# Expert results kept as rounded upper half and rest, transposed back by pairs of one-pass matmuls with an identity

## The chip, the core and the metric

The program runs on one core of one Trainium2 chip. The core has a matrix engine (TensorE: PE in the profile, its weight loads are listed apart as PEld), a vector engine (DVE), a scalar engine (ACT), a general engine (GpSimd, POOL) and a queue for transfers (SP). The metric is the device time of one execution in microseconds. Kernels are compared by the median of several runs.

## The reference

A patch embedding, an attention layer with two softmaxes per head, and a mixture of eight experts of which each of the 1024 tokens takes two. Only the last part matters here; 269 slots (`cap`) per expert, model width 256, hidden width 1024:

```python
probs = softmax(xf @ Wg); topv, topi = top_k(probs, K)
...
expert_in = buf[:e * cap].reshape(e, cap, d)
h = gelu(jnp.einsum('ecd,edh->ech', expert_in, W1) + b1[:, None, :])
y = jnp.einsum('ech,ehd->ecd', h, W2) + b2[:, None, :]
...
out = (gathered * w).reshape(n, K, d).sum(axis=1).reshape(b, s, d)
```

## The kernel before, in words

The first 160 us are the embedding, the attention and the routing, in eight groups of 128 tokens; tokens are scattered to their expert slots in a DRAM buffer. Then the eight experts run one after the other on PE. No scheduler orders the work: each engine's program is written out by hand and waits on semaphores.

For expert `e` PE runs `first_layer(e)` (eight hidden blocks `j`, six matmuls each, lines 992 to 994), `slots_across(e + 1)` (the next expert's tokens transposed, lines 961 and 964) and `second_layer(e)` (two output halves `c`, 24 matmuls each, lines 1009 to 1011). Between `j` = 3 and `j` = 4 of `first_layer(e)` stands `slot_rows(e - 1)`, the way back of the expert before. The last expert's `slot_rows(7)` comes after everything else. All layer matmuls are of kind float32r ("one pass"): each operand is kept as a rounded upper half (`w_hi`, `x_hi`, `hid_hi`) and the rest (`w_lo`, `x_lo`, `hid_lo`), and three products (hi hi, hi lo, lo hi) are accumulated. Their moving operand has 270 columns, 269 slots and one of padding (`NS` = 270, `CAP` = 269).

The second layer gives `y` transposed: 128 of the 256 features in the partitions, slots along the columns, in `bank[4]` and `bank[5]`. Then:

- DVE, `bias_out(e)`, line 721, waits for `l2_done` and writes `yT` = result + b2 to SBUF in float32, one instruction for each half, then `yt_ready`;
- PE, `slot_rows(e)`, lines 973 and 977, waits for `yt_ready` and transposes `yT` to rows of slots: two transposes for the 13 slots left over beyond 256 (`y_rest`), four for the 256 (`y_whole`). A transpose is a matmul in transpose mode with the data as stationary operand and `ident` (float32) as moving operand;
- ACT, `rows_out(e)`, lines 518 and 521, inside `gelu(e + 1)` after `j` = 4, multiplies the rows by the gate weights into `yr`;
- POOL, `add_rows(e)`, line 394, adds the rows to the output in DRAM with three indirect transfers; it waits for `yr_ready`, for `back_ready` (token numbers, DVE line 746, written after `split_hid(e + 1)`) and for the landing of the expert's before.

ACT's order for one expert is: eight gelus (line 528) with four roundings of the next first-layer weights (line 418) between them, `slots_out(e + 1)`, four roundings of the next second-layer weights (line 510). DVE's order is: `split_hid(e)` (two instructions for each `j`, lines 771 and 773), `tokens_of_slots(e - 1)`, `split_slots(e + 1)`, `weights_of_slots(e + 1)`, `split_second(e + 1)` (line 761), `bias_out(e)`. At the start of the program DVE fills `neglam` (line 600) and then `wgc` (line 604), after the constants that POOL makes.

Of the kernel before, what the change touches and what calls it, by code (L numbers as in the profile page):

```python
# [7 lines left out]
F32R = mybir.dt.float32r  # L8
U32 = mybir.dt.uint32
ALU = mybir.AluOpType  # L10
ACT = mybir.ActivationFunctionType
AX = mybir.AxisListType

P = 128
# [5 lines left out]
D = 256  # L20
DC = D // P
# [11 lines left out]
CAP = int(math.ceil(N * K / E * 1.05))  # L33
SLOTS = E * CAP
NS = CAP + CAP % 2
SP2 = CAP // P
ST = CAP - SP2 * P
# [4 lines left out]
TURNS = SP2 + 1  # L42
# [7 lines left out]
def vit_tower(nc, xh, wt, tok_b, wq, wk, wv, wo, lam, gamma, beta, wg, w1, b1, w2, b2, out):  # L50
    ctx = ExitStack()
    with ctx:
        def sb(name, shape, dt=F32):
            return ctx.enter_context(nc.sbuf_tensor(name, shape, dt))

        def sem(name):
            return ctx.enter_context(nc.semaphore(name))
# [8 lines left out]
        b2_sb = sb("b2_sb", [P, E, DC])  # L66
        rows = sb("rows", [P, 3, D])
        ident = sb("ident", [P, P])
        same = sb("same", [P, GI, S])
        upper = sb("upper", [P, P])  # L70
        ones = sb("ones", [P, P])
# [44 lines left out]
        def sbf(name, shape, dt=F32):  # L116
# [39 lines left out]
        choice = sb("choice", [P, 2, TURNS])  # L156
        weigh = sb("weigh", [P, 2, TURNS])
        back = sb("back", [P, 2, TURNS], U32)
        yT = sb("yT", [P, 2, DC, CAP])
        yr = sb("yr", [P, 2, TURNS, D])  # L160

        psum = ctx.enter_context(nc.psum_tensor("psum", [P, 8, 512], F32))
        bank = [psum[:, i, :] for i in range(8)]
# [3 lines left out]
        xt_whole = bank[6].rearrange("p (c s) -> p c s", c=DC)  # L167
        xt_rest = bank[3][:, 0:DC * ST].rearrange("p (c s) -> p c s", c=DC)
        y_whole = bank[6].rearrange("p (t d) -> p t d", t=SP2)
        y_rest = bank[3][0:ST, D:2 * D]  # L170

        x_in = [sem(f"x_in{g}") for g in range(G)]
        wt_in, rows_in, lam_in, wk_in, wq_in, wv_in, wo_in, small_in = (sem(n) for n in (
# [22 lines left out]
                             "x2t_ready", "lg_done", "ld_ready", "le_ready"))  # L196
        sel_ready, cum_done, cum_read, send_ready, prev_ready, wg_sum, wg_ready = (sem(n) for n in (
            "sel_ready", "cum_done", "cum_read", "send_ready", "prev_ready", "wg_sum", "wg_ready"))
        sent = [sem(f"sent{i}") for i in range(2)]

        meta_ready, w_half, w_ready, back_ready = (sem(n) for n in ("meta_ready", "w_half", "w_ready", "back_ready"))
        w1_rounded, w1_split, w2_rounded, w2_split, padded, x_rounded, h_rounded, h_split = (sem(n) for n in (
            "w1_rounded", "w1_split", "w2_rounded", "w2_split", "padded", "x_rounded", "h_rounded", "h_split"))
        xt_done, x_ready, l1_done, h_done, l2_done, yt_ready, yr_done, yr_ready = (
            sem(n) for n in ("xt_done", "x_ready", "l1_done", "h_done", "l2_done", "yt_ready", "yr_done", "yr_ready"))
        base_done, added = sem("base_done"), sem("added")

        block = ctx.enter_context(nc.Block())
# [197 lines left out]
        def _(act):  # L406
# [97 lines left out]
            def round_second(e):  # L504
                act.wait_ge(w2_in[e % 2], 16 * (e // 2 + 1))
                if e >= 2:
                    act.wait_ge(l2_done, (e - 1) * DC)
                for q in range(WQ):
                    c = slice(q * W2C, (q + 1) * W2C)
                    act.activation(w2_hi[:, e % 2, c], w2_sb[:, e % 2, c], ACT.Copy).then_inc(w2_rounded, 1)  # L510

            def rows_out(e):
                r = e % 2
                act.wait_ge(w_ready, e + 1)
                if e >= 2:
                    act.wait_ge(added, 16 * TURNS * (e - 1))
                act.wait_ge(yr_done, e * 2 + 1)
                act.activation(yr[0:ST, r, SP2, :], y_rest, ACT.Copy, scale=weigh[0:ST, r, SP2:TURNS]).then_inc(yr_ready, 1)
                act.wait_ge(yr_done, e * 2 + 2)
                for t in range(SP2):  # L520
                    ins = act.activation(yr[:, r, t, :], y_whole[:, t, :], ACT.Copy, scale=weigh[:, r, t:t + 1])
                ins.then_inc(yr_ready, 1)

            def gelu(e):
                for j in range(HC):
                    h = ring[j % 4][:, 0:NS]
                    act.wait_ge(l1_done, e * HC + j + 1)
                    act.activation(h, h, ACT.Gelu_apprx_tanh, bias=b1_sb[:, e, j:j + 1]).then_inc(h_done, 1)  # L528
                    if e + 1 < E and j in (0, 2, 6, 7):
                        round_first(e + 1, (0, 2, 6, 7).index(j))  # L530
                    if e >= 1 and j == 4:
                        rows_out(e - 1)

            def slots_out(e):
                act.wait_ge(xt_done, (e + 1) * 2)
                if e >= 2:
                    act.wait_ge(l1_done, (e - 1) * HC)
                act.activation(x_hi[:, e % 2, :, 0:SP2 * P], xt_whole, ACT.Copy)
                act.activation(x_hi[:, e % 2, :, SP2 * P:CAP], xt_rest, ACT.Copy).then_inc(x_rounded, 1)

            act.wait_ge(small_in, 48)
            round_second(0)
            act.activation(warm[:, :], half[:, :], ACT.Gelu_apprx_tanh)
            slots_out(0)
            for e in range(E):
                gelu(e)
                if e + 1 < E:
                    slots_out(e + 1)
                    round_second(e + 1)
            rows_out(E - 1)  # L550

        @block.vector
        def _(dve):
            steps = [0]

            def then(ins):

                settled(did(ins))
# [40 lines left out]
            then(dve.tensor_tensor(neglam[:, 0:1], lam_e[:, 1:2], lam_e[:, 0:1], ALU.subtract))  # L599
            then(dve.tensor_scalar(neglam[:, 1:2], neglam[:, 0:1], -LAMBDA_INIT, None, ALU.add))  # L600
            dve.wait_ge(made, MADE)
            dve.wait_ge(wg_sum, 1)
            for c in range(DC):
                ins = dve.scalar_tensor_tensor(out=wgc[:, c, :], in0=bank[7][:, D:D + E], scalar=-1.0 / D, in1=wg_sb[:, c, :],
                                               op0=ALU.mult, op1=ALU.add)
# [110 lines left out]
            def bias_out(e, r):  # L716
                if e >= 2:
                    dve.wait_ge(yr_done, (e - 1) * 2)
                for c in range(DC):
                    dve.wait_ge(l2_done, e * DC + c + 1)  # L720
                    dve.tensor_scalar(yT[:, r, c, :], bank[4 + c][:, 0:CAP], b2_sb[:, e, c:c + 1], None,
                                      ALU.add).then_inc(yt_ready, 1)

            def weights_of_slots(e, r):

# [55 lines left out]
            for e in range(E):  # L781
                split_hid(e)
                if e >= 1:
                    tokens_of_slots(e - 1, (e - 1) % 2)
                if e + 1 < E:
                    split_slots(e + 1)
                    weights_of_slots(e + 1, (e + 1) % 2)
                if e + 1 < E:
                    split_second(e + 1)
                bias_out(e, e % 2)  # L790
# [3 lines left out]
        def _(pe):  # L794
# [151 lines left out]
            for c in range(DC):  # L946
                mm = pe.matmul(bank[7][:, D:D + E], ones[:, :], wg_sb[:, c, :], start=(c == 0), stop=(c == DC - 1))
# [4 lines left out]
            def slots_across(e):  # L952
                r = e % 2
                pe.wait_ge(xg_in[r], 32 * (e // 2 + 1))
                if e >= 1:
                    pe.wait_ge(x_ready, e)
                if e >= 2:
                    pe.wait_ge(yr_ready, (e - 1) * 2)
                for c in range(DC):
                    for t in range(SP2):  # L960
                        mm = pe.transpose(xt_whole[:, c, t * P:(t + 1) * P], xg[:, r, t, c * P:(c + 1) * P], ident[:, :])
                mm.then_inc(xt_done, 1)
                for c in range(DC):
                    mm = pe.transpose(xt_rest[:, c, :], xg[0:ST, r, SP2, c * P:(c + 1) * P], ident[0:ST, 0:ST])
                mm.then_inc(xt_done, 1)

            def slot_rows(e):
                r = e % 2
                pe.wait_ge(yt_ready, (e + 1) * DC)
                if e >= 1:  # L970
                    pe.wait_ge(yr_ready, e * 2)
                for c in range(DC):
                    mm = pe.transpose(y_rest[:, c * P:(c + 1) * P], yT[:, r, c, SP2 * P:CAP], ident[:, :])
                mm.then_inc(yr_done, 1)
                for c in range(DC):
                    for t in range(SP2):
                        mm = pe.transpose(y_whole[:, t, c * P:(c + 1) * P], yT[:, r, c, t * P:(t + 1) * P], ident[:, :])
                mm.then_inc(yr_done, 1)

            def first_layer(e):  # L980
# [16 lines left out]
            def second_layer(e):  # L997
                r = e % 2
                for c in range(DC):
# [11 lines left out]
                        mm = pe.matmul(y, w2_lo[:, r, k], hid_hi[:, j, :], start=False, stop=(j == HC - 1))  # L1011
                    mm.then_inc(l2_done, 1)

            slots_across(0)
            pe.wait_ge(padded, 1)
            for e in range(E):
                first_layer(e)
                if e + 1 < E:
                    slots_across(e + 1)
                second_layer(e)  # L1020
            slot_rows(E - 1)


# [36 lines left out]
```

## Time and profile before

| what | value |
|---|---|
| median of 3 runs | 287.63 us (286.29 to 288.02) |
| profiled execution, its own time | 287.1 us |
| span of its trace (first to last instruction) | 285.0 us |
| busy PE / DVE / ACT / POOL | 83% / 67% / 47% / 48% |

A PE record's duration is longer than the time that it keeps the engine, since records overlap. What an instruction costs PE is therefore read from the distance between starts ("spacing"). Times are microseconds from the start of the span; rows read "start, duration, engine, line, operation, tiles, count".

### The profile page before, as it was taken

Reading aid. Unit: us, or ns where it says so; the run is one execution under the profiler, and the core shown is the slowest. Engines: PE = TensorE matmul, PEld = TensorE weight load, DVE = VectorE, ACT = ScalarE, POOL = GpSimd, SP = SyncE. Lnnn points to the kernel's source line nnn. Section 1 sums busy time; section 2 is a strip of 40 time slices with the busy share of each in tenths; the row PEclk is TensorE's granted clock in tenths of the full one; section 3 lists DMA queues with packets and bytes.
Section 4 is the critical chain, followed back from the end, with each engine's and each line's share of the span. In section 5 each row is a group of like instructions: output and inputs, shape, how many; then the busy total and the mean of one; then the engine's idle time right before and its main releaser. Section 6 shows DMA issues by size and latency. Waiting matters only on the chain.

```text
span 285.0 us, 6144 instructions
## 1 busy us (share of the span) xinstructions
PE 237.1 (83%) x2276; PEld 219.4 (77%) x2276; DVE 192.1 (67%) x577; ACT 133.5 (47%) x308; POOL 136.4 (48%) x160
## 2 busy tenths in 40 slices
PE   0987979699999999866851299999999999999920
PEld 0876878598989898755740199999999999999920
DVE  4142562557777779896677168798989898989500
ACT  1021535072727574725414065758584848482310
POOL 7010304131727174755434033386868686856264
PEclk9999999799999999995775589999999999999985
DMA  6923185312242524251111664447566483303033
GB/s 204 341 78 90 28 255 184 94 25 73 81 163 77 169 79 163 83 177 40 38 37 65 235 189 149 188 154 220 188 187 220 155 259 118 39 2 41 0 39 39
DMA packets 14758, 35.38 MB, mean 124 GB/s; under 512 B 3397, under 2 KB 7434, under 8 KB 12682
## 3 DMA queue, kind: packets, MB, share of 16 engines
q1 hardware_dynamic: 11402, 30.66, 32.0%
q0 software_dynamic: 3328, 4.34, 8.2%
q8 instruction: 18, 0.29, 0.4%
q14 instruction: 10, 0.08, 0.1%
HBM read 25.00 MB, written 7.90 MB: 115 GB/s over the span
## 4 chain that ended last, share of the span: by engine, by line
PE 62%; SPq 11%; DVE 9%; DMA 7%; issue 4%; ACT 3%; POOL 3%; POOLq 1%; ACTq 0%
PE psum L823 6%; PE psum L992 6%; PE psum L994 6%; PE psum L993 5%; PE psum L1009 5%; PE psum L1010 5%; PE psum L1011 5%; SPq L239 5%; PE psum L857 4%; PE psum L844 4%; PE psum L803 3%; DMA b_sb<-in_b 3%; PE psum L880 3%; PE psum L870 2%; POOL out L394 2%
## 5 line engine op out<-in xcount | busy, mean ns | idle before, releaser
L337 POOL TENSOR_TENSOR w_lo<-w_sb,w_hi 128x512 fp32r<-128x512 f32 x32 | 43.0, 1435 | 32.4 <-ACT w_hi L418 32.4
L394 POOL DMA_INDIRECT out<-yr,back x24 | 38.2, 1590 | 19.0 <-issue 9.7
L528 ACT ACTIVATE psum<-psum,b_sb 128x270 f32<-128x270 f32 x64 | 28.2, 446 | 36.7 <-PE psum L994 35.8
L328 POOL TENSOR_TENSOR rstd<-var,half 128x1 f32<-128x1 f32 x24 | 14.1, 588 | 59.8 <-DVE var L580 31.6
L992 PE MATMUL psum<-x_hi,w_hi 128*128 128x270 f32 x128 | 38.1, 298 | 1.6 <-issue 1.6
L1009 PE MATMUL psum<-hid_hi,w_hi 128*128 128x270 f32 x128 | 37.6, 294 | 0.0
L994 PE MATMUL psum<-x_hi,w_lo 128*128 128x270 f32 x128 | 37.4, 292 | 0.0
L993 PE MATMUL psum<-x_lo,w_hi 128*128 128x270 f32 x128 | 37.4, 292 | 0.0
L1010 PE MATMUL psum<-hid_lo,w_hi 128*128 128x270 f32 x128 | 36.8, 288 | 0.0
L1011 PE MATMUL psum<-hid_hi,w_lo 128*128 128x270 f32 x128 | 36.8, 288 | 0.0
L771 DVE CAST hid_hi<-psum 128x270 fp32r<-128x270 f32 x64 | 27.8, 434 | 10.0 <-ACT psum L528 10.0
L803 PE MATMUL psum<-wt_sb,x_sb 128*128 128x256 f32 x96 | 25.2, 420 | 7.1 <-DMA wt_sb<-in_wt 7.1
L773 DVE TENSOR_TENSOR hid_lo<-psum,hid_hi 128x270 fp32r<-128x270 f32 x64 | 28.2, 440 | 2.2
L447 ACT ACTIVATE pf<-psum 128x512 f32<-128x512 f32 x32 | 17.6, 595 | 23.5 <-PE psum L857 23.4
L803 PEld LDWEIGHTS psum<-wt_sb,x_sb 128*128 128x128 f32 x96 | 19.8, 211 | 10.6 <-DMA wt_sb<-in_wt 7.0
L992 PEld LDWEIGHTS psum<-x_hi,w_hi 128*128 128x128 f32 x128 | 24.8, 194 | 1.7 <-issue 1.7
L993 PEld LDWEIGHTS psum<-x_lo,w_hi 128*128 128x128 f32 x128 | 24.9, 194 | 0.0
L994 PEld LDWEIGHTS psum<-x_hi,w_lo 128*128 128x128 f32 x128 | 24.8, 193 | 0.0
L1009 PEld LDWEIGHTS psum<-hid_hi,w_hi 128*128 128x128 f32 x128 | 24.2, 189 | 0.2
L1010 PEld LDWEIGHTS psum<-hid_lo,w_hi 128*128 128x128 f32 x128 | 24.3, 189 | 0.0
L1011 PEld LDWEIGHTS psum<-hid_hi,w_lo 128*128 128x128 f32 x128 | 24.2, 189 | 0.0
L844 PE MATMUL psum<-kblk,qz 128*32 128x128 f32 x512 | 16.5, 283 | 6.8 <-DMA kblk<-kT 6.6
(138 smaller groups left out, 515.8 us busy)
## 6 DMA issues: line engine op xcount, KB each, us to landing
w_sb<-in_w SPq DMA_DIRECT2D x16, 1024.0 KB, 5.3
x_sb<-in_xh SPq DMA_DIRECT2D x8, 384.0 KB, 3.9
xbuf<-empty SPq DMA_DIRECT2D x8, 260.0 KB
xg<-xbuf SPq DMA_DIRECT2D x8, 260.0 KB
kblk<-kT SPq DMA_DIRECT2D x64, 32.0 KB, 2.0
out<-h_sb SPq DMA_DIRECT2D x8, 128.0 KB
wt_sb<-in_wt SPq DMA_DIRECT2D x1, 768.0 KB, 5.8
wk_sb<-in_wk SPq DMA_DIRECT2D x1, 512.0 KB, 7.5
```

Of the source, the lines that this page charges most:

```text
L337: pool.tensor_tensor(w1_lo[:, e % 2, c], w1_sb[:, e % 2, c], w1_hi[:, e % 2, c], ALU.subtract).then_inc(w1_split, 1)
L394: pool.indirect_dma_start(out=out[:, :], out_offset=bass.IndirectOffsetOnAxis(ap=back[0:n, e % 2, t:t + 1], axis=0), in_=yr[0:n, e % 2, t, ...
L528: act.activation(h, h, ACT.Gelu_apprx_tanh, bias=b1_sb[:, e, j:j + 1]).then_inc(h_done, 1)
L773: dve.tensor_tensor(hid_lo[:, j, :], h, hid_hi[:, j, :], ALU.subtract).then_inc(h_split, 1)
L803: mm = pe.matmul(bank[min(g, 1)][:, 0:D], x_sb[:, g, c, :], wt_sb[:, c, :], start=(c == 0), stop=(c == IC - 1))
L844: mm = pe.matmul(bank[2][q * STRIP:(q + 1) * STRIP, c * P:(c + 1) * P], qz[:, c * PAIRS + q, 2 * n:2 * n + 2, :], kblk[:, :, c, i * S:(i + ...
L992: pe.matmul(h, w1_hi[:, r, k], x_hi[:, r, c, :], start=(c == 0), stop=False)
L993: pe.matmul(h, w1_hi[:, r, k], x_lo[:, r, c, :], start=False, stop=False)
L994: mm = pe.matmul(h, w1_lo[:, r, k], x_hi[:, r, c, :], start=False, stop=(c == DC - 1))
L1009: pe.matmul(y, w2_hi[:, r, k], hid_hi[:, j, :], start=(j == 0), stop=False)
L1010: pe.matmul(y, w2_hi[:, r, k], hid_lo[:, j, :], start=False, stop=False)
L1011: mm = pe.matmul(y, w2_lo[:, r, k], hid_hi[:, j, :], start=False, stop=(j == HC - 1))
```

## The change

`yT` goes. In its place stand `y_hi` and `y_lo`, both float32r and 270 columns wide. ACT gets a `bias_out(e, r)` of its own, after the roundings for the next expert and before its next gelu: it waits for `l2_done` and writes `y_hi` = result + b2, rounded. DVE's `bias_out` now waits for that (`y_rounded`) and writes `y_lo` = result + b2 - `y_hi`. In `slot_rows` each of the six transposes is replaced by two accumulated float32r matmuls with `eye`, a float32r copy of `ident` that DVE makes once near the start. The rest of 13 slots is handled as 14.

```diff
+        eye = sb("eye", [P, P], F32R)
...
-        yT = sb("yT", [P, 2, DC, CAP])
+        y_hi = sb("y_hi", [P, 2, DC, NS], F32R)
+        y_lo = sb("y_lo", [P, 2, DC, NS], F32R)
...
-        y_rest = bank[3][0:ST, D:2 * D]
+        y_rest = bank[3][0:NS - SP2 * P, D:2 * D]
...
+            def bias_out(e, r):
+                if e >= 2:
+                    act.wait_ge(yr_done, (e - 1) * 2)
+                for c in range(DC):
+                    act.wait_ge(l2_done, e * DC + c + 1)
+                    act.activation(y_hi[:, r, c, :], bank[4 + c][:, 0:NS], ACT.Identity,
+                                   bias=b2_sb[:, e, c:c + 1]).then_inc(y_rounded, 1)
...
+                bias_out(e, e % 2)
...
             dve.wait_ge(made, MADE)
+            dve.tensor_copy(eye[:, :], ident[:, :]).then_inc(eye_ready, 1)
...
-                    dve.wait_ge(l2_done, e * DC + c + 1)
-                    dve.tensor_scalar(yT[:, r, c, :], bank[4 + c][:, 0:CAP], b2_sb[:, e, c:c + 1], None,
-                                      ALU.add).then_inc(yt_ready, 1)
+                    dve.wait_ge(y_rounded, e * DC + c + 1)
+                    dve.scalar_tensor_tensor(out=y_lo[:, r, c, :], in0=bank[4 + c][:, 0:NS], scalar=b2_sb[:, e, c:c + 1],
+                                             in1=y_hi[:, r, c, :], op0=ALU.add, op1=ALU.subtract).then_inc(yt_ready, 1)
...
-                    mm = pe.transpose(y_rest[:, c * P:(c + 1) * P], yT[:, r, c, SP2 * P:CAP], ident[:, :])
+                    pe.matmul(y_rest[:, c * P:(c + 1) * P], y_hi[:, r, c, SP2 * P:NS], eye[:, :], start=True, stop=False)
+                    mm = pe.matmul(y_rest[:, c * P:(c + 1) * P], y_lo[:, r, c, SP2 * P:NS], eye[:, :], start=False, stop=True)
...
-                        mm = pe.transpose(y_whole[:, t, c * P:(c + 1) * P], yT[:, r, c, t * P:(t + 1) * P], ident[:, :])
+                        y = y_whole[:, t, c * P:(c + 1) * P]
+                        pe.matmul(y, y_hi[:, r, c, t * P:(t + 1) * P], eye[:, :], start=True, stop=False)
+                        mm = pe.matmul(y, y_lo[:, r, c, t * P:(t + 1) * P], eye[:, :], start=False, stop=True)
```

PE's program around `slot_rows(0)`, inside the first layer of expert 1 (moving operand, then stationary operand; the shape is stationary columns x moving columns). Before:

```order
L992 MATMUL psum<-x_hi,w_hi 128x270
L993 MATMUL psum<-x_lo,w_hi 128x270
L994 MATMUL psum<-x_hi,w_lo 128x270
L973 MATMUL psum<-ident,yT 13x128 x2
L977 MATMUL psum<-ident,yT 128x128 x4
L992 MATMUL psum<-x_hi,w_hi 128x270
L993 MATMUL psum<-x_lo,w_hi 128x270
```

The same place of the changed kernel:

```order
L986 MATMUL psum<-eye,y_hi 14x128
L987 MATMUL psum<-eye,y_lo 14x128
L986 MATMUL psum<-eye,y_hi 14x128
L987 MATMUL psum<-eye,y_lo 14x128
L992 MATMUL psum<-eye,y_hi 128x128
L993 MATMUL psum<-eye,y_lo 128x128
L992 MATMUL psum<-eye,y_hi 128x128
L993 MATMUL psum<-eye,y_lo 128x128
L992 MATMUL psum<-eye,y_hi 128x128
L993 MATMUL psum<-eye,y_lo 128x128
L992 MATMUL psum<-eye,y_hi 128x128
L993 MATMUL psum<-eye,y_lo 128x128
```

Six instructions have become twelve, at the same place of the stream and between the same neighbours (which are lines 1008 to 1010 there).

ACT's program between the second-layer roundings and the next expert's first gelus, with the semaphores that each waits for. Before:

```order
L510 ACTIVATE w_hi<-w_sb 128x512 [waits w2_in1]
L510 ACTIVATE w_hi<-w_sb 128x512 x3
L528 ACTIVATE psum<-psum,b_sb 128x270 [waits l1_done]
L418 ACTIVATE w_hi<-w_sb 128x512 [waits l1_done,w1_in0]
L528 ACTIVATE psum<-psum,b_sb 128x270 [waits l1_done] x2
```

After:

```order
L513 ACTIVATE w_hi<-w_sb 128x512 [waits w2_in1]
L513 ACTIVATE w_hi<-w_sb 128x512 x3
L549 ACTIVATE y_hi<-psum,b_sb 128x270 [waits l2_done] x2
L531 ACTIVATE psum<-psum,b_sb 128x270 [waits l1_done]
L421 ACTIVATE w_hi<-w_sb 128x512 [waits l1_done,w1_in0]
L531 ACTIVATE psum<-psum,b_sb 128x270 [waits l1_done] x2
```

Two instructions have come in ahead of the next expert's first gelu.

DVE's program at the same place, the end of `split_second` and the first splits of the next expert. Before:

```order
L761 TENSOR_TENSOR w_lo<-w_sb,w_hi 128x512 [waits w2_rounded] x4
L721 TENSOR_SCALAR yT<-psum,b_sb 128x269 [waits l2_done] x2
L771 CAST hid_hi<-psum 128x270 [waits l2_done,h_done]
L773 TENSOR_TENSOR hid_lo<-psum,hid_hi 128x270 [waits h_rounded]
L771 CAST hid_hi<-psum 128x270 [waits h_done]
```

After:

```order
L774 TENSOR_TENSOR w_lo<-w_sb,w_hi 128x512 [waits w2_rounded] x4
L734 SCALAR_TENSOR_TENSOR y_lo<-psum,b_sb,y_hi 128x270 [waits y_rounded] x2
L784 CAST hid_hi<-psum 128x270 [waits l2_done,h_done]
L786 TENSOR_TENSOR hid_lo<-psum,hid_hi 128x270 [waits h_rounded]
L784 CAST hid_hi<-psum 128x270 [waits h_done]
```

The two instructions keep their place; they now wait for ACT's, not for PE's.

## Rows read from the trace of the kernel before

**Rows 1.** Busy time by stretch: x is the count, then clock, DMA share, GB/s.
```profile
core 0: us, PE busy (x) PEld busy (x) DVE busy (x) ACT busy (x) POOL busy (x), PEclk, DMA share, GB/s
177.10:190.60 13.50, 13.50 (x110) 13.26 (x109) 10.84 (x28) 9.05 (x21) 6.75 (x5) 1.00 0.43 163
190.60:204.10 13.50, 13.50 (x110) 13.26 (x109) 12.10 (x30) 9.04 (x21) 9.93 (x7) 1.00 0.59 198
```

**Rows 2.** Timeline of PE around one `slot_rows`.
```profile
194.31 0.29 PE L994 MATMUL psum<-x_hi,w_lo 128*128 128x270 f32 x1
194.44 0.38 PE L973 MATMUL psum<-ident,yT 128*13 128x128 f32 x2
194.65 0.60 PE L977 MATMUL psum<-ident,yT 128*128 128x128 f32 x4
195.22 0.29 PE L993 MATMUL psum<-x_lo,w_hi 128*128 128x270 f32 x1
```

**Rows 3.** Weight loads by line: duration ns min/median/max, first and last start, form.
```profile
L973 PEld LDWEIGHTS psum<-ident,yT x16: 89/93/94, 180.8 to 272.6; 128*13 128x13 f32 x16
L977 PEld LDWEIGHTS psum<-ident,yT x32: 139/141/143, 181.0 to 273.0; 128*128 128x128 f32 x32
L844 PEld LDWEIGHTS psum<-kblk,qz x512: 106/110/178, 26.2 to 124.3; 128*32 128x32 f32 x171
L896 PEld LDWEIGHTS psum<-wgc,x2T x32: 186/192/333, 61.9 to 148.2; 128*128 128x128 f32 x32
L992 PEld LDWEIGHTS psum<-x_hi,w_hi x128: 187/188/334, 163.6 to 265.3; 128*128 128x128 f32 x128
```

**Rows 4.** Timeline of loads from the next tokens' transposes into the second layer.
```profile
198.64 0.20 PEld L964 LDWEIGHTS psum<-ident,xg 13*128 13x128 f32 x2 [0.17 <-issue]
198.86 0.19 PEld L1009 LDWEIGHTS psum<-hid_hi,w_hi 128*128 128x128 f32 x1
198.97 0.19 PEld L1010 LDWEIGHTS psum<-hid_lo,w_hi 128*128 128x128 f32 x1
```

**Rows 5.** Timeline of float32 products: 8 moving columns (loads), then 128 (matmuls).
```profile
61.86 0.53 PEld L896 LDWEIGHTS psum<-wgc,x2T 128*128 128x128 f32 x4
60.19 1.95 PE L823 MATMUL psum<-xnT,wq_sb 128*128 128x128 f32 x16
```

**Rows 6.** Timeline from one expert to the next: PE, then ACT, then DVE.
```profile
204.85 0.29 PE L1011 MATMUL psum<-hid_hi,w_lo 128*128 128x270 f32 x1
204.98 0.29 PE L992 MATMUL psum<-x_hi,w_hi 128*128 128x270 f32 x1
201.78 0.61 ACT L510 ACTIVATE w_hi<-w_sb 128x512 fp32r<-128x512 f32 x1
205.94 0.46 ACT L528 ACTIVATE psum<-psum,b_sb 128x270 f32<-128x270 f32 x1 [3.55 <-PE psum L994]
205.19 0.90 DVE L721 TENSOR_SCALAR yT<-psum,b_sb 128x269 f32<-128x269 f32 x2
206.43 0.44 DVE L771 CAST hid_hi<-psum 128x270 fp32r<-128x270 f32 x1 [0.34 <-ACT psum L528]
```

**Rows 7.** Timeline of the end of the program: DVE, ACT, POOL.
```profile
264.27 0.44 DVE L771 CAST hid_hi<-psum 128x270 fp32r<-128x270 f32 x1 [0.29 <-ACT psum L528]
268.16 0.16 DVE L746 CAST back<-meta 128x3 uint32<-128x3 f32 x1
273.47 0.82 ACT L521 ACTIVATE yr<-psum,weigh 128x256 f32<-128x256 f32 x2
269.07 1.60 POOL L394 DMA_INDIRECT out<-yr,back  x1 [7.16 <-DVE back L746]
276.34 1.58 POOL L394 DMA_INDIRECT out<-yr,back  x1 [2.15 <-DMA out<-yr,back]
```

**Rows 8.** DVE instructions by line, durations as in the third group.
```profile
L613 DVE SCALAR_TENSOR_TENSOR t<-psum,mv,rows x8: 474/476/476, 48.4 to 144.6; 128x256 f32<-128x256 f32 x8
```

**Rows 9.** Timeline of DVE near the start of the program.
```profile
17.56 0.15 DVE L600 TENSOR_SCALAR neglam<-neglam 128x1 f32<-128x1 f32 x1
18.23 0.42 DVE L589 TENSOR_TENSOR h_sb<-h_sb,rows 128x256 f32<-128x256 f32 x1
24.52 0.42 DVE L576 TENSOR_TENSOR h_sb<-psum,rows 128x256 f32<-128x256 f32 x1 [5.87 <-PE psum L803]
```

More of the change, by code:

```diff
@@ L198, in vit_tower @@
             "sel_ready", "cum_done", "cum_read", "send_ready", "prev_ready", "wg_sum", "wg_ready"))
+        eye_ready = sem("eye_ready")
         sent = [sem(f"sent{i}") for i in range(2)]
@@ L203, in vit_tower @@
             "w1_rounded", "w1_split", "w2_rounded", "w2_split", "padded", "x_rounded", "h_rounded", "h_split"))
-        xt_done, x_ready, l1_done, h_done, l2_done, yt_ready, yr_done, yr_ready = (
-            sem(n) for n in ("xt_done", "x_ready", "l1_done", "h_done", "l2_done", "yt_ready", "yr_done", "yr_ready"))
+        xt_done, x_ready, l1_done, h_done, l2_done, y_rounded, yt_ready, yr_done, yr_ready = (
+            sem(n) for n in ("xt_done", "x_ready", "l1_done", "h_done", "l2_done", "y_rounded", "yt_ready", "yr_done", "yr_ready"))
         base_done, added = sem("base_done"), sem("added")
@@ L517, in rows_out @@
                 act.wait_ge(yr_done, e * 2 + 1)
-                act.activation(yr[0:ST, r, SP2, :], y_rest, ACT.Copy, scale=weigh[0:ST, r, SP2:TURNS]).then_inc(yr_ready, 1)
+                act.activation(yr[0:ST, r, SP2, :], y_rest[0:ST, :], ACT.Copy, scale=weigh[0:ST, r, SP2:TURNS]).then_inc(yr_ready, 1)
                 act.wait_ge(yr_done, e * 2 + 2)
@@ L1012, in second_layer @@
                     mm.then_inc(l2_done, 1)
+            pe.wait_ge(eye_ready, 1)
             slots_across(0)
```

## The prediction

> **What bounds the kernel now.** I read the busy time by stretch first, over two whole experts [rows 1]: in 13.50 us PE is busy 13.50 us, in both, at a granted clock of 1.00 (the 2.4 GHz level). DVE is busy 10.8 to 12.1 us, ACT 9.0, POOL 6.8 to 9.9. So in the expert stage PE alone sets the pace, and what lengthens its stream lengthens the kernel, if nothing behind it takes the difference up.
>
> Then the timeline of PE around one `slot_rows` [rows 2]. Line 994 starts at 194.31. Layer matmuls follow each other at 0.125 us (204.85 to 204.98 in [rows 6]), so without the transposes line 992 would have started at 194.435 and line 993 at 194.56. Line 993 starts at 195.22. The six transposes cost 0.66 us, 0.11 us each.
>
> Last, the end of the program [rows 7]. The token numbers of expert 6 (DVE, line 746) are written at 268.16, after all of `split_hid(7)`; only then POOL begins its three transfers at 269.07, and those of expert 7 wait for their landing, until 276.34. The rows of expert 7 are ready on ACT at 273.47 + 0.82 = 274.29. So there are 2.05 us of slack in the last expert's way back, while all that stands ahead of `j` = 4 of the first layer of expert 7 is on the path: DVE is idle 0.29 us before that block (264.27), it waits for it. That puts seven `slot_rows` (experts 0 to 6) on the path, and takes the eighth off it.
>
> **The change part by part.** *PE.* Seven times, six transposes of 0.66 us go and twelve float32r matmuls come, with 128 moving columns. No float32r matmul of the trace is narrower than 270 columns, so the price is bounded from both sides.
>
> From below: if the 0.125 us of a layer matmul shrank with the columns, 128 of 270 give 0.059 us, twelve give 0.71 us: +0.05 us each time, +0.3 us over seven. From above: if a float32r matmul costs 0.125 us whatever its width, twelve give 1.50 us: +0.84, +5.9 over seven.
>
> Between the two decides the weight load, since the data are the stationary operand and each of the twelve loads a new one. Loads show two speeds [rows 3]. Those in transpose mode take 93 ns for 13 columns and 141 for 128: 48 ns for 115 more columns, one clock each at 2.4 GHz. Those of float32 matmuls take 110 ns for 32 columns and 192 for 128: 82 ns for 96 more, two clocks each. The float32r load takes 188 ns for 128 columns, like the second kind. Two rows show what this costs when streaming doesn't cover it. The four products of line 896 stream 8 columns only, yet their loads take 0.53 us: less the last one's 0.192, three spacings of 0.11 us [rows 5]. And when the second layer begins, after a transpose of 13 columns that covers nothing, the float32r load of line 1009 starts at 198.86 and the next, which waits until that one's matmul has begun, at 198.97: 0.11 us [rows 4]. In the layers the load is hidden, since 270 columns stream for about 0.11 us; in the new `slot_rows` only 128 columns stream ahead of it, about half.
>
> So I take 0.11 us for each step to a stationary operand of 128 columns: eight into `y_whole` and one back into line 992 of the kernel before, 9 x 0.11 = 0.99 us. Among the four rest products the next operand has 14 columns, a load of some 12 ns by the two-clock slope; there the stream sets the spacing. 128 columns at one a clock are 0.053 us, and the layers show 0.0125 us over their 270 columns (0.125 - 0.1125); I take 0.066, three times: 0.20 us. Together 1.19 us for 0.66: +0.53 us, seven times **+3.7 us**. If the narrow stream were no faster than a float32 one (line 823: 16 starts in 1.95 us, so 0.11 each [rows 5]), all twelve would cost 0.11, 1.34 with that row's 0.112: +0.68, +4.8 over seven.
>
> The Trainium skill ("TensorE: Matmul & The Clock Gate", section "LDWEIGHTS (loading the stationary operand)") gives a load as its column count divided by 1.2 GHz, so 107 ns for 128 columns, and this speaks against products that load 128 and stream 128. The trace agrees where it shows the load uncovered (0.11 us), but not for transposes. With 107 ns the nine steps would be 0.96 us and the sum +3.5 us.
>
> *ACT.* Two instructions more per expert, like a gelu in shape and place, 0.46 us each [rows 6]. ACT ended its roundings at 202.39 and was idle 3.55 us until the gelu at 205.94. The first half of the second layer is released 24 matmuls of 0.125 us ahead of the second, at 202.14; its instruction fits into the idle time. The second is released at the end of line 1011, 204.85 + 0.29 = 205.14, and ends near 205.7: 0.2 us ahead of the gelu. Cost nothing. Without that cover, queued behind it are the gelu, DVE's split and, four blocks later, PE; even 0.3 us late would be taken up, since PE asks for the first hidden block only at `j` = 4, after 3 us.
>
> *DVE.* A subtraction with two tensors takes the place of an addition with one. Line 721's two take 0.90 us together and end at 206.09 [rows 6]; the nearest row of the new form takes 0.476 us for 256 columns [rows 8]. The second waits for ACT, starts near 205.75 and ends near 206.25. The next split starts at 206.43: 0.2 us of cover, and behind it the same 3 us. `yt_ready`, now near 206.25, is asked for at 207.98 (24 matmuls of 0.125 after 204.98). Nothing.
>
> *End.* For expert 7, ACT's instruction comes ahead of DVE's: +0.5 us, and the longer `slot_rows(7)` +0.53; rows are ready at 275.3, still 1.0 us ahead of 276.34 [rows 7]. Nothing. *Start.* The copy to `eye`, 128 columns and so at most the 0.42 us of line 589's 256, stands after line 600; DVE is idle 5.87 us soon after [rows 9]. Nothing. There is no transfer more or less.
>
> **Sum.** 287.1 us of the profiled execution + 3.7 = 290.8. The median of the runs stands 0.5 us above that execution, so for a median: 287.6 + 3.7 = **291.3 us**.
>
> **The rivals.** All times for a median.
>
> *Loads covered after all* (within 1%, not slower by more). If the load of the next operand starts ahead of the matmul before it, only the streams count: 0.059 to 0.066 each, 0.71 to 0.79 us, +0.3 to +0.9 us: 287.9 to 288.5. For it: in transpose mode a 128-column load costs less (two loads of line 964 in 0.20 us [rows 4]). Against it: float32r's 188 ns and both uncovered rows. It decides if the spacing of the new products is under 0.09.
>
> *Loads half covered.* Spacing midway between 0.059 and 0.11, 0.085: 9 x 0.085 + 0.20 = 0.96, +0.30, +2.1: 289.7. Only a partial overlap could do it; the spacing of line 896 speaks against it. The Trainium skill (same page, section "Back-to-back issue gap") has 81 ns for load and matmul pairs of 128 columns in a stream; twelve such would be 0.97 us, by that +2.2 us.
>
> *All twelve at 0.11 to 0.125*: +4.8 to +5.9, 292.4 to 293.5. For it: every row of the trace with 128 columns moving has a spacing of 0.11. Against: those are float32, with two clocks a column; float32r has one.
>
> *One pass only when wide.* If a narrow float32r product takes what a float32 product takes, two records of 0.112, the twelve cost 2.69 us, +2.03 each time, +14.2; the last expert's way back then outgrows its 2.05 us of slack by 0.5 (0.5 + 2.03 - 2.05). 302.3. For it: that no narrow float32r product is in the trace leaves it open; against: the float32r load and stream look the same in both layers, one record for one product.
>
> *Faster*: DVE's or ACT's work would have to shorten PE's stream, and PE waits for neither.
>
> **How the numbers follow.** Forecast, loads uncovered: 0.55. All at 0.11 or more: 0.10. Half covered: 0.10. Covered: 0.10. Float32 speed when narrow: 0.12. Faster by some unseen gain: 0.03. About 1% is what a measurement of this kernel can tell from no change; 1% above 287.6 is 290.5. The forecast's own spread (spacing 0.10 to 0.115) is 290.6 to 291.6, and I leave 0.08 of its 0.55 under the mark. Slower: 0.47 + 0.10 + 0.12 = 0.69. Within 1%: 0.08 + 0.10 + 0.10 = 0.28. Faster: 0.03. The range takes in the covered and half covered cases and the upper bound of +5.9, and leaves out 302 and faster (0.15): 287.7 to 293.7.
>
> **What would show it.** In the changed profile: the products of `y_whole` (its lines 992 and 993) spaced 0.11 and those of the rest 0.066; the stretch from the last matmul of `j` = 3 to the first of `j` = 4 longer by 0.53; the expert period 14.0 us, not 13.5; PE still without idle time; POOL's last three transfers still released by the landing of the three before. A spacing under 0.09 or over 0.13 makes the sum wrong; idle time of PE ahead of `slot_rows` would mean that the ACT and DVE steps are not covered.

## The result, and the profile after

The changed kernel is slower: it stands to the kernel before at a ratio of 1.0093, with a 95% interval of 1.0057 to 1.0129, which is +2.7 us on the 288.01 us of before (median of 20 runs). Ten of its own twenty runs, the profiled one among them, lay more than 1.5% above the fastest and stand outside that ratio, while the median over all twenty, 292.78 us, is 4.8 us above before's. A second set of runs (the last experiment below) gave 1.0139 (1.0085 to 1.0193), +4.0 us on 288.24. The forecast was 291.3 us, +3.7.

The stretch of two experts, as in [rows 1] (columns as there):

```profile
187.70:201.76 14.06, 14.06 (x117) 13.84 (x116) 12.23 (x30) 9.89 (x24) 9.98 (x7) 1.00 0.60 190
201.76:215.82 14.06, 14.06 (x117) 13.84 (x115) 12.24 (x30) 9.88 (x24) 9.98 (x7) 1.00 0.59 190
```

PE is still busy without a gap, at the same granted clock, and one expert takes 14.06 us, not 13.50 to 13.55. The chain of work that ended last shows the same period, by the transposes that open each next expert:

```profile
173.78 0.44 PE psum L974 x4
...
258.14 0.44 PE psum L974 x4
```

The same two rows of the chain of before:

```profile
171.16 0.44 PE psum L961 x4
...
252.44 0.44 PE psum L961 x4
```

Six periods lie between the two, 84.36 us or 14.06 each in the changed kernel, 81.28 us or 13.55 each before. The difference is 0.51 us per expert; seven times that is 3.6 us.

Where it comes from is the timeline of PE at `slot_rows`, the answer to [rows 2]:

```profile
197.41 0.29 PE L1010 MATMUL psum<-x_hi,w_lo 128*128 128x270 f32 x1
197.53 0.22 PE L986 MATMUL psum<-eye,y_hi 128*14 128x128 f32 x1
197.59 0.23 PE L987 MATMUL psum<-eye,y_lo 128*14 128x128 f32 x1
197.65 0.23 PE L986 MATMUL psum<-eye,y_hi 128*14 128x128 f32 x1
197.71 0.23 PE L987 MATMUL psum<-eye,y_lo 128*14 128x128 f32 x1
197.77 0.28 PE L992 MATMUL psum<-eye,y_hi 128*128 128x128 f32 x1
197.88 0.27 PE L993 MATMUL psum<-eye,y_lo 128*128 128x128 f32 x1
198.00 0.28 PE L992 MATMUL psum<-eye,y_hi 128*128 128x128 f32 x1
...
198.55 0.28 PE L993 MATMUL psum<-eye,y_lo 128*128 128x128 f32 x1
198.66 0.34 PE L1008 MATMUL psum<-x_hi,w_hi 128*128 128x270 f32 x1
198.84 0.29 PE L1009 MATMUL psum<-x_lo,w_hi 128*128 128x270 f32 x1
```

The products of the rest are spaced 0.06 us, those of `y_whole` 0.11 us (197.77, 197.88, 198.00; eight of them from 197.77 to 198.66). Without the twelve, line 1009 would start two layer matmuls after 197.41, at 197.66; it starts at 198.84. The twelve cost 1.18 us, the six transposes cost 0.66. The loads of the same place, from the last of the rest on:

```profile
197.65 0.10 PEld L987 LDWEIGHTS psum<-eye,y_lo 128*14 128x14 f32 x1
197.72 0.19 PEld L992 LDWEIGHTS psum<-eye,y_hi 128*128 128x128 f32 x1
197.82 0.19 PEld L993 LDWEIGHTS psum<-eye,y_lo 128*128 128x128 f32 x1
197.94 0.19 PEld L992 LDWEIGHTS psum<-eye,y_hi 128*128 128x128 f32 x1
```

A load of 14 columns takes 0.09 to 0.10 us from start to end, one of 128 columns 0.19, as the layers' did in [rows 3]; and the loads of 128 follow each other at 0.11 us, as the matmuls do. From the second on, each begins 0.05 to 0.06 us after the start of the matmul before it (197.82 after 197.77), not with it. So these rows alone leave two readings: a load of two clocks a column that covers the stream, or a load of one clock a column that waits for the stream to end (0.053 us each for 128 columns, 0.11 us together). The experiments on the stream and on the load decide between them.

The profiled execution took 293.2 us, with a span 6.2 us longer than before's. Not all of that is the change. Cut at the transposes that open each expert's tokens, by their starts in PE's timeline: the first such row starts 1.17 us later (161.74 against 160.57), the first expert takes 1.45 us more (161.74 to 173.62, 11.88 us, against 160.57 to 171.00, 10.43), six periods take 3.08 us more, the remainder 0.50. The last two, 3.6 us together, are the change; the last experiment comes back to the 1.17. The 1.45 us are the clock, which stood at the lower level (0.50) for a longer part of the first expert in this execution than in another of the same kernel. The same columns, this execution first and then the second set's:

```profile
164.00:170.00 6.00, 5.22 (x23) 5.25 (x24) 3.33 (x11) 2.26 (x5) 1.28 (x1) 0.50 0.77 279
170.00:174.00 4.00, 4.00 (x31) 3.98 (x29) 3.34 (x9) 2.52 (x7) 1.29 (x1) 0.88 0.05 20
```

```profile
166.00:170.00 4.00, 2.83 (x12) 2.87 (x13) 1.89 (x8) 1.25 (x4) 0.02 (x1) 0.50 0.73 217
170.00:174.00 4.00, 4.00 (x33) 4.00 (x33) 3.50 (x9) 2.73 (x6) 2.56 (x2) 0.99 0.57 225
```

In the first, PE works on the layers from 164.78 and gets the full level only within the stretch that begins at 170 (0.88 in its mean); in the second it begins at 167.16 and has the full level nearly from 170 on (0.99). There the first expert took 10.43 us, as in the kernel before. So these 1.45 us come and go between executions of one kernel.

### The profile page after: what moved, and what is told of

Same layout as the page of the kernel before. It is cut to its first block, busy times and chain, and to the rows that moved or that the text cites. A ratio compares the mean times of both kernels' runs of the same rounds, so it can differ in the third digit from the quotient of the medians.

```text
span 291.2 us, 6264 instructions
## 1 busy us (share of the span) xinstructions
PE 242.4 (83%) x2324; PEld 225.1 (77%) x2324; DVE 193.1 (66%) x578; ACT 140.5 (48%) x324; POOL 136.1 (47%) x160
## 4 chain that ended last, share of the span: by engine, by line
PE 62%; SPq 11%; DMA 7%; DVE 6%; issue 5%; POOL 5%; ACT 3%; POOLq 1%; ACTq 0%
PE psum L836 6%; PE psum L1008 6%; PE psum L1010 6%; PE psum L1009 6%; PE psum L1025 5%; PE psum L1026 5%; PE psum L1027 5%; SPq L242 5%; PE psum L857 4%; PE psum L870 4%; PE psum L816 3%; DMA b_sb<-in_b 3%; PE psum L893 2%; POOL out L397 2%; PE psum L883 2%
## 5 line engine op out<-in xcount | busy, mean ns | idle before, releaser
L1008 PE MATMUL psum<-x_hi,w_hi 128*128 128x270 f32 x128 | 38.7, 303 | 1.6 <-issue 1.6
L1009 PE MATMUL psum<-x_lo,w_hi 128*128 128x270 f32 x128 | 38.1, 298 | 0.0
L1010 PE MATMUL psum<-x_hi,w_lo 128*128 128x270 f32 x128 | 38.1, 298 | 0.0
L816 PE MATMUL psum<-wt_sb,x_sb 128*128 128x256 f32 x96 | 24.4, 410 | 6.4 <-DMA wt_sb<-in_wt 6.4
L1008 PEld LDWEIGHTS psum<-x_hi,w_hi 128*128 128x128 f32 x128 | 25.5, 199 | 1.7 <-issue 1.7
L816 PEld LDWEIGHTS psum<-wt_sb,x_sb 128*128 128x128 f32 x96 | 19.2, 206 | 9.7 <-DMA wt_sb<-in_wt 6.4
L1009 PEld LDWEIGHTS psum<-x_lo,w_hi 128*128 128x128 f32 x128 | 25.6, 200 | 0.0
L1010 PEld LDWEIGHTS psum<-x_hi,w_lo 128*128 128x128 f32 x128 | 25.5, 199 | 0.0
L857 PE MATMUL psum<-kblk,qz 128*32 128x128 f32 x512 | 17.2, 291 | 7.1 <-DMA kblk<-kT 7.1
```

The lines of the kernel that those rows point to most:

```text
L816: mm = pe.matmul(bank[min(g, 1)][:, 0:D], x_sb[:, g, c, :], wt_sb[:, c, :], start=(c == 0), stop=(c == IC - 1))
L857: mm = pe.matmul(bank[2][q * STRIP:(q + 1) * STRIP, c * P:(c + 1) * P], qz[:, c * PAIRS + q, 2 * n:2 * n + 2, :], kblk[:, :, c, i * S:(i + ...
L1008: pe.matmul(h, w1_hi[:, r, k], x_hi[:, r, c, :], start=(c == 0), stop=False)
L1009: pe.matmul(h, w1_hi[:, r, k], x_lo[:, r, c, :], start=False, stop=False)
L1010: mm = pe.matmul(h, w1_lo[:, r, k], x_hi[:, r, c, :], start=False, stop=(c == DC - 1))
```

## The experiments

The theory: the loss is PE's alone, twelve products in place of six transposes on a path that PE bounds, where each step to a new one-pass operand of 128 columns takes 0.11 us because the load takes two clocks a column and a stream of 128 columns hides only half of it. The rivals: part of the loss comes from ACT's and DVE's new steps; the narrow stream, not the load, is slow; load and stream follow one another; the end of the program takes part. "Period" is the mean of six experts, between the transposes of the second and of the eighth.

| kernel | period, us | change of seven periods against 13.55, us | ratio to before (95%) |
|---|---|---|---|
| changed | 14.06 | +3.6 | 1.0093 (1.0057 to 1.0129) |
| PE's part alone | 14.06 | +3.6 | 1.0106 (1.0028 to 1.0184) |
| ACT's step and DVE's wait alone | 13.54 | -0.1 | 1.0023 (0.9996 to 1.0050) |
| last expert alone | 13.54 | -0.1 | 0.9988 (0.9946 to 1.0030) |
| stream of 256 | 14.11 | +3.9 | one execution, 292.3 us |
| half the load | 13.65 | +0.7 | 1.0019 (0.9970 to 1.0067) |
| upper half alone | 13.48 | -0.5 | 0.9969 (0.9930 to 1.0008) |
| before, token numbers earlier | 13.55 | 0 | 0.9926 (0.9886 to 0.9966) |
| changed, again | 14.06 | +3.6 | 1.0139 (1.0085 to 1.0193) |

**PE's part alone.** ACT's step goes; DVE writes both halves.

```diff
-                bias_out(e, e % 2)
...
-                    dve.wait_ge(y_rounded, e * DC + c + 1)
+                    dve.wait_ge(l2_done, e * DC + c + 1)
+                    dve.tensor_scalar(y_hi[:, r, c, :], bank[4 + c][:, 0:NS], b2_sb[:, e, c:c + 1], None,
+                                      ALU.add).then_inc(y_rounded, 1)
+                    dve.wait_ge(y_rounded, e * DC + c + 1)
```

> ACT's new step is taken out again: DVE writes both y_hi and y_lo, PE keeps the pairs of one-pass products. My theory (the cost is PE's alone, each step to a new 128-column stationary operand takes 0.11 us, ACT and DVE are covered): products of y_whole spaced 0.11, of the rest 0.06, expert period 14.06 us as in the changed kernel, +3.7 us against before. Rival (part of the cost comes from ACT's step or DVE's wait for it): a shorter period than 14.06 and less than +3 us.

The timeline of PE shows the spacings of the changed kernel:

```profile
195.51 0.22 PE L988 MATMUL psum<-eye,y_hi 128*14 128x128 f32 x1
195.57 0.23 PE L989 MATMUL psum<-eye,y_lo 128*14 128x128 f32 x1
...
195.76 0.27 PE L994 MATMUL psum<-eye,y_hi 128*128 128x128 f32 x1
195.87 0.27 PE L995 MATMUL psum<-eye,y_lo 128*128 128x128 f32 x1
```

0.06 and 0.11 again, and the period is 14.06 us. Taking ACT's step away gives nothing back.

**ACT's step and DVE's wait alone.** ACT writes `y_hi`, and DVE waits for it, as in the changed kernel; then DVE writes a float32 `yT` as before, and PE transposes that. DVE's subtraction isn't in this run.

```diff
-                    dve.scalar_tensor_tensor(out=y_lo[:, r, c, :], in0=bank[4 + c][:, 0:NS], scalar=b2_sb[:, e, c:c + 1],
-                                             in1=y_hi[:, r, c, :], op0=ALU.add, op1=ALU.subtract).then_inc(yt_ready, 1)
+                    dve.tensor_scalar(yT[:, r, c, :], bank[4 + c][:, 0:CAP], b2_sb[:, e, c:c + 1], None,
+                                      ALU.add).then_inc(yt_ready, 1)
...
-                        pe.matmul(y, y_hi[:, r, c, t * P:(t + 1) * P], eye[:, :], start=True, stop=False)
-                        mm = pe.matmul(y, y_lo[:, r, c, t * P:(t + 1) * P], eye[:, :], start=False, stop=True)
+                        mm = pe.transpose(y, yT[:, r, c, t * P:(t + 1) * P], ident[:, :])
```

> The other half: ACT's step writing y_hi, DVE's wait for it and the copy to eye stay, but DVE writes yT in float32 and PE transposes it as before. My theory: expert period 13.55 us as before, 0 us against before (within 0.3%). Rival (ACT and DVE carry part of the cost): +1 us or more, and idle time of PE ahead of slot_rows.

Six experts in one stretch (columns as in [rows 1]):

```profile
177.00:258.00 81.00, 81.00 (x649) 79.58 (x648) 71.84 (x171) 59.19 (x138) 55.34 (x40) 1.00 0.51 163
```

ACT carries its new instructions (59.19 us busy; the kernel before has 54.26 in the same stretch), PE is busy without a gap, and the period is 13.54 us. The ratio's interval ends at 0.9996 and 1.0050, so a cost of up to 1.4 us outside these stretches isn't excluded by the times; the trace shows none inside them. DVE's subtraction is in the run before this one, behind an addition that DVE makes besides, and there the period was no longer than the changed kernel's.

**The last expert alone.** Experts 0 to 6 go by transposes of `yT`, expert 7 by the pairs.

```diff
+                    if e < E - 1:
+                        dve.wait_ge(l2_done, e * DC + c + 1)
+                        dve.tensor_scalar(yT[:, r, c, :], bank[4 + c][:, 0:CAP], b2_sb[:, e, c:c + 1], None,
+                                          ALU.add).then_inc(yt_ready, 1)
+                        continue
...
+                        if e < E - 1:
+                            mm = pe.transpose(y, yT[:, r, c, t * P:(t + 1) * P], ident[:, :])
+                            continue
```

> Experts 0 to 6 go back by float32 transposes of yT as before; only expert 7 by the pairs of products with ACT's step. My theory (the last way back has 2 us of slack, since POOL waits for the landing of expert 6's rows): rows of expert 7 ready about 1 us later, POOL's last three transfers not later after the three before them, 0 us against before. Rival (the end is on the path): +0.5 to +1.1 us.

The end, ACT's last rows and the first of POOL's last three transfers:

```profile
275.84 0.84 ACT L525 ACTIVATE yr<-psum,weigh 128x256 f32<-128x256 f32 x2 [0.34 <-PE psum L1006]
277.82 1.58 POOL L398 DMA_INDIRECT out<-yr,back  x1 [2.25 <-DMA out<-yr,back]
```

The rows are ready at 276.68, POOL goes on 1.14 us later, released by the landing of the transfers before, as in [rows 7]. There the rows were ready 2.05 us ahead. So the new way back of the last expert uses 0.9 of its 2.05 us of slack, and the time stays.

**A stream of 256.** The eight products of `y_whole` stream an identity beside zeros and accumulate both feature halves; for that the loop over the slots is now the outer one.

```diff
+            dve.memset(eye2[:, :, :].bitcast(F32), 0.0).then_inc(eye_ready, 1)
...
+            for c in range(DC):
+                dve.tensor_copy(eye2[:, c, c * P:(c + 1) * P], ident[:, :])
...
-                for c in range(DC):
-                    for t in range(SP2):
-                        y = y_whole[:, t, c * P:(c + 1) * P]
-                        pe.matmul(y, y_hi[:, r, c, t * P:(t + 1) * P], eye[:, :], start=True, stop=False)
-                        mm = pe.matmul(y, y_lo[:, r, c, t * P:(t + 1) * P], eye[:, :], start=False, stop=True)
+                for t in range(SP2):
+                    for c in range(DC):
+                        y = y_whole[:, t, :]
+                        pe.matmul(y, y_hi[:, r, c, t * P:(t + 1) * P], eye2[:, c, :], start=(c == 0), stop=False)
+                        mm = pe.matmul(y, y_lo[:, r, c, t * P:(t + 1) * P], eye2[:, c, :], start=False, stop=(c == DC - 1))
```

> The eight products of y_whole stream 256 columns, not 128: the moving operand is the identity in one half and zeros in the other, and both feature halves accumulate into rows of 256. Same number of products, same stationary operands. My theory (the load of 128 columns sets the spacing): 0.12 for 0.11, expert period 14.06 to 14.2, about +0.6 us against the changed kernel. Rival (a narrow one-pass stream takes two clocks a column, and that sets the spacing): if it goes on so, 0.22, period 14.9, +6 us; if it is fast from 256 columns on, this run alone does not tell the two apart, and the run with half the load does.

```profile
197.22 0.28 PE L997 MATMUL psum<-eye,y_hi 128*128 128x256 f32 x1
197.34 0.28 PE L998 MATMUL psum<-eye,y_lo 128*128 128x256 f32 x1
197.46 0.29 PE L1013 MATMUL psum<-x_hi,w_hi 128*128 128x270 f32 x1
```

In the timeline of PE twice the columns cost 0.12 us for 0.11. Eight such products lengthen the period by 0.05 us. A load of one clock a column that waits for the stream would give 0.053 + 0.107 = 0.16 here, so load and stream do not follow one another. Nor is streaming what the narrow products pay for, unless a stream became fast only from some width on; the rest's 0.06, with the same 128 moving columns, speaks against that, and the next run settles it.

**Half the load.** 64 stationary columns in `y_whole`, the stream as it was; the other 64 slots' rows are left out.

```diff
-                        y = y_whole[:, t, c * P:(c + 1) * P]
-                        pe.matmul(y, y_hi[:, r, c, t * P:(t + 1) * P], eye[:, :], start=True, stop=False)
+                        y = y_whole[0:64, t, c * P:(c + 1) * P]
+                        pe.matmul(y, y_hi[:, r, c, t * P:t * P + 64], eye[:, :], start=True, stop=False)
```

(and the same for `y_lo`).

> The products of y_whole take 64 of each 128 slots as stationary operand; the stream stays at 128 columns. The rows of the other 64 slots are left out. My theory (two clocks for each column of a one-pass load): 64 columns take 0.053 us, as long as the stream, spacing 0.06 for 0.11; slot_rows 0.77 us for 1.17, expert period 13.65, about +0.8 us against before. Rival (the stream of 128 columns takes two clocks a column): spacing stays 0.11, period 14.06, +3.7 us.

Starts in PE's timeline, then durations by line, as in [rows 3], of a load and of its matmul:

```profile
198.24 0.22 PE L992 MATMUL psum<-eye,y_hi 128*64 128x128 f32 x1
198.30 0.22 PE L993 MATMUL psum<-eye,y_lo 128*64 128x128 f32 x1
198.36 0.22 PE L992 MATMUL psum<-eye,y_hi 128*64 128x128 f32 x1
```

```profile
L992 PEld LDWEIGHTS psum<-eye,y_hi x32: 133/135/138, 184.5 to 277.8; 128*64 128x64 f32 x32
L992 PE MATMUL psum<-eye,y_hi x32: 221/223/225, 184.6 to 277.9; 128*64 128x128 f32 x32
```

The load takes 135 ns, between the 94 of 14 columns and the 192 of 128: 41 ns for 50 columns, 57 for 64 more, about two clocks at 2.4 GHz each. The matmul streams the same 128 columns at a spacing of 0.06 us, and the period falls from 14.06 to 13.65, 0.41 us. Nine steps to an operand of 128 columns at 0.11 have become eight at 0.06 and one at 0.11: 0.40. (A load of one clock a column behind the stream would give 0.053 + 0.027 = 0.08.) The load sets the spacing; a narrow one-pass stream is not slow.

**The upper half alone.** The products with `y_lo` are left out, so the rows carry the rounded half only.

```diff
-                        pe.matmul(y, y_hi[:, r, c, t * P:(t + 1) * P], eye[:, :], start=True, stop=False)
-                        mm = pe.matmul(y, y_lo[:, r, c, t * P:(t + 1) * P], eye[:, :], start=False, stop=True)
+                        mm = pe.matmul(y, y_hi[:, r, c, t * P:(t + 1) * P], eye[:, :], start=True, stop=True)
```

(and the same in the rest).

> The products with y_lo are left out on PE, so the rows carry the rounded upper half alone; six one-pass products with new operands stand for six float32 transposes. ACT and DVE do all they do in the changed kernel. My theory: 0.06 + 5 x 0.11 = 0.61 us for 0.66, expert period 13.5, -0.3 us against before: per instruction the one-pass product saves nothing over the float32 transpose, and the whole loss is the second product. Rival (a cost per slot_rows that doesn't go with the number of products, such as a change of mode): clearly more than 13.55.

```profile
196.46 0.29 PE L1008 MATMUL psum<-x_hi,w_lo 128*128 128x270 f32 x1
196.59 0.28 PE L986 MATMUL psum<-eye,y_hi 128*14 128x128 f32 x2
196.71 0.61 PE L991 MATMUL psum<-eye,y_hi 128*128 128x128 f32 x4
197.33 0.28 PE L1007 MATMUL psum<-x_lo,w_hi 128*128 128x270 f32 x1
```

Line 1007 would start at 196.71 without the six; they cost 0.62 us, the six float32 transposes of [rows 2] 0.66. One for one, a one-pass product saves a few hundredths of a microsecond for all six, and only in the rest of 14 slots (0.06 for 0.11). The four products into separate places are spaced 0.11 too, so it isn't the accumulating in pairs that costs. There is no cost that goes with `slot_rows` as such, and the whole loss of the change is the second product.

**The kernel before, with the token numbers earlier.** The one step on DVE that held POOL back is moved.

```diff
+                    if j == 5 and e == E - 1:
+                        tokens_of_slots(e - 1, (e - 1) % 2)
...
-                if e >= 1:
+                if 1 <= e < E - 1:
                     tokens_of_slots(e - 1, (e - 1) % 2)
```

> The kernel before, with one step moved: the token numbers of expert 6 are written ahead of block 5 of the last expert's splits on DVE, not after block 7. My theory (POOL's three transfers of expert 6 start late only because of that, and hold back the last three): they start near 266.2, not 269.07; the last three then wait for the rows of expert 7 (274.3) and start at 275.0, not 276.34: -1.3 us. Rival (the last transfers are held by something else): 0.

The end of this kernel, ACT's last rows and POOL's first and fourth transfers:

```profile
273.31 0.82 ACT L521 ACTIVATE yr<-psum,weigh 128x256 f32<-128x256 f32 x2
266.45 1.60 POOL L394 DMA_INDIRECT out<-yr,back  x1 [4.69 <-DVE back L746]
274.41 1.58 POOL L394 DMA_INDIRECT out<-yr,back  x1 [2.84 <-ACT yr L521]
```

Expert 6's transfers start at 266.45, not 269.07, and the last three now wait for ACT's rows (274.13), not for a landing. The fourth starts at 274.41 for 276.34. The transposes of the eighth expert start at 252.12 here and at 252.28 before, so 1.8 us are gained at the end, where 1.3 was expected: the estimate put 0.7 us between the rows and POOL's transfer, as after a landing (275.62 to 276.34 in the chain of before), and after ACT it is 0.28. Its ratio is 0.9926, -2.1 us on 288.24 (-3.3 to -1.0). This version beats both kernels.

**The changed kernel again.**

> The changed kernel once more, for its size. My theory: +3.7 us against before, expert period 14.06; what goes beyond that in single runs is the first expert, where PE still runs at the lower of its two clock levels for a stretch of changing length. Rival (a further loss in the first 160 us or in the first expert that comes with the change): those stretches longer than before's in every trace.

The period is 14.06 us, and the first expert takes 10.43 us as in the kernel before: for the first expert the rival falls with that one trace. For the part ahead of the experts it doesn't. The first token transposes start at 164.13 us here and at 161.74 in the first trace of the changed kernel, against 160.57 before: later in both, as the rival said. But they start anywhere from 160.41 to 164.00 in the five kernels above that have the changed kernel's program up to there (PE's part alone, ACT's step and DVE's wait alone, last expert, half load, upper half). And for the last four of these, what the ratio gives on before's median less what seven periods give is +0.7, -0.3, -0.2 and -0.5 us, each with an interval of 0.8 to 1.4 us to either side. Their mean is about zero, so a steady loss of over a microsecond ahead of the experts isn't in them; a smaller one isn't excluded. The ratio of this set, 1.0139, and the first one, 1.0093, both have 1 + 3.6 / 288 = 1.0125 in their intervals.

## Why the prediction was right

*What bounds.* PE alone, in both kernels: no gap at `slot_rows`, the period longer by what `slot_rows` is longer. Shown by the two single parts: PE's carries all of it, ACT's step and DVE's wait none.

*The price of a product.* 0.11 us was taken for each step to 128 one-pass columns, from an uncovered load [rows 4], and 0.11 was measured. 0.066 was taken for the rest; it is 0.06. Together 1.19 predicted, 1.18 measured; +3.7 us predicted, +3.6 by the trace. Only the place of one of the nine steps is another: the first product of `y_whole` starts 0.06 us after the rest, not 0.11, and line 1009 starts 0.18 after line 1008 in place of 0.125, which makes up for it. The reason given, two clocks a column in the load, is shown by the run with half the load and by the one with twice the stream.

*ACT and DVE.* The margins were predicted at 0.2 us each. Ahead of one gelu and one split of the changed kernel (timelines of ACT and of DVE):

```profile
265.05 0.49 ACT L549 ACTIVATE y_hi<-psum,b_sb 128x270 fp32r<-128x270 f32 x1 [2.43 <-PE psum L1027]
265.81 0.46 ACT L531 ACTIVATE psum<-psum,b_sb 128x270 f32<-128x270 f32 x1 [0.27 <-PE psum L1010]
265.06 1.01 DVE L734 SCALAR_TENSOR_TENSOR y_lo<-psum,b_sb,y_hi 128x270 fp32r<-128x270 f32 x2
266.30 0.44 DVE L784 CAST hid_hi<-psum 128x270 fp32r<-128x270 f32 x1 [0.23 <-ACT psum L531]
```

0.27 us on ACT and 0.23 on DVE are left. ACT's instruction is a little longer than taken (0.49 for 0.46), with no consequence; DVE's two take 1.01, as taken (0.50 each).

*The end.* 1.0 us of slack was predicted to remain. In the changed kernel:

```profile
280.65 0.84 ACT L524 ACTIVATE yr<-psum,weigh 128x256 f32<-128x256 f32 x2 [0.35 <-PE psum L993]
282.49 1.58 POOL L397 DMA_INDIRECT out<-yr,back  x1 [2.10 <-DMA out<-yr,back]
```

281.49 to 282.49: 1.0 us, and POOL is still released by a landing. Seven of the eight `slot_rows` count, which the run with the last expert alone shows.

*The start.* The copy to `eye` takes 0.226 us. That it costs nothing is not shown: the first token transposes start anywhere between 159.0 and 164.1 us in the ten profiled executions, and 0.2 us can't be seen in that. (The kernel with ACT's step and DVE's wait alone, which has the copy, starts them at 160.41, the kernel before at 160.57.) The ratios of the last experiment bound it only at about a microsecond.

*The rivals.* "Loads covered" and "half covered" fall by the spacing of 0.11, "all twelve at 0.11" by the rest's 0.06, "one pass only when wide" by the run with half the load. The time, though, decides less than the trace: the first ratio lies just inside the forecast's mark of 1%, its interval (+1.6 to +3.7 us) also holds the "half covered" case's +2.1, and it holds +3.6 only near its upper end. What tells them apart is the period. It is read from one execution of each kernel, but the three with all twelve products on PE in every expert agree on 14.06 us, and the four with transposes in experts 0 to 6 on 13.54 to 13.55.

## What to carry to other kernels

In these runs, where each product loads a new stationary operand, its price was the longer of load and stream: with 128 moving columns 0.06 us for 14 or 64 stationary ones (the stream; a load of 64 takes no longer) and 0.11 for 128 (the load), and with 128 stationary columns 0.12 us for 256 moving ones and 0.125 for 270 (the stream again). Two products of 128 by 128 at 0.11 can't beat one float32 transpose, which costs 0.11 here, so "fewer passes" has to be counted in operand loads first. And a step that an engine writes late in its program (here expert 6's token numbers) can hold back a queue that ends the kernel: look there before the matmuls.

## What was not expected of the hardware

The first expert took about one of two lengths in the profiled executions, whatever the kernel: 10.43 to 10.63 us in four of them (the kernel before, PE's part alone, half the load, the changed one again) and 11.71 to 11.88 us in the six others, by how long the clock stayed at its lower level after the idle time ahead of the experts. That is up to 1.45 us, over a third of the effect under study. Together with 1.2 us that the part ahead of the experts took longer, it made +6.1 us of +3.6 when one profiled execution of each kernel was set against the other. In the changed kernel's second profile the first expert was short, but the part ahead of it took 3.6 us longer than before's; why that part varies so isn't shown.
